# Graph attention softmax: carried values enter by one operation, score halves are added earlier

## The chip, the cores and the metric

The kernel runs on one core of a Trainium2 chip. The engines of the core are TensorE (PE in the profile), VectorE (DVE), ScalarE (ACT), GpSimd (POOL) and SyncE (SP), which issues most DMA transfers. The metric is the device time of one execution in microseconds; the time of a kernel is the median of its timed runs.

## The reference

Two graph layers over 50,000 nodes of 256 features and 25,000 edges, sorted by destination. The change lies in the attention weights of the first layer:

```python
e = leaky_relu(a_s[:, src] + a_d[:, dst], 0.2)     # 8 heads; edges and one self loop per node
m = segment_max(e_h, dst); ex = exp(e_h - m[dst])  # per head
alpha = ex / segment_sum(ex, dst)[dst]
out = segment_sum(h_h[src] * alpha[:, None], dst)
```

The second layer needs, per node, the sum of edge weights `deg = segment_sum(ew, col)` and `1/sqrt(deg)`, where the weight of an edge is `sigmoid(silu(edge_attr @ W1 + b1) @ W2 + b2)` and a self loop weighs 1. A segment is the run of edges with the same destination.

## The kernel before

The program is a row of blocks with a barrier between them: an edge and node stage, a softmax stage, the products of the first layer, its normalization, and two stages for the second layer. The change touches the first two.

**Edge stage** (lines 259 to 648). 49 blocks, each of 512 edges and 1,024 nodes. GpSimd gathers the rows of both ends of each edge; PE turns their difference and the destination rows around, and multiplies both by small vectors to get the scores. For float32 accuracy each operand is split into a high part (rounded by a copy) and a low part (the rest), so the vectors `v_diff` and `v_dst` have 32 columns: 8 heads times {self loop, edge} times {high, low}. The product, 32 rows of 512 scores, lands in PSUM bank 3; ACT copies all 32 rows to `sc` (`scores_out`, L616) and SP stores them in the table `scores`. The same block also projects 1,024 nodes: four times, PE turns 256 rows (L519), ACT makes the high part `xn_hi` (L600), DVE the low part `xn_lo` (L443, `node_low`), PE multiplies (L531 to L533) into banks 6 and 7, and DVE copies both banks to `nrow` (L453, `node_rows_out`). The next product that uses banks 6 and 7 waits for these copies.

The order on each engine is written out by hand and is strict. For DVE a block is `first` and then `second`; in `first` stand, one behind the other, `node_low(b, 0)`, the rows of the block before, `node_low(b, 1)`, `d_lo` (L462), the rows of quarter 0 (L453), `x_lo` (L467), `node_low(b, 2)`, the rows of quarter 1. On PE the product of quarter 1 (`node_product(b, 1)`) waits for the rows of quarter 0.

**Softmax stage** (lines 655 to 931). The edges of a head are cut into 14 pieces of 1,792 which lie on partitions: 8 heads give 112 partitions (`SP_ROWS`), and 14 more carry the edge weights of the second layer (the degree rows; `RP` is 126). DVE adds the high and low halves of the scores (L852), applies the leaky ReLU (L853) and takes the larger of self loop and edge (L855). Then `run_scan` runs four times: maximum forward, maximum backward, sum forward, sum backward. Each scans a piece from a neutral start (L830), sends the last value of each piece through PE to one partition, scans the 126 pieces there (L841), sends the carried values back (L843), and then scans all pieces once more from the carried value (L844). `same_p` and `same_n` tell whether an edge has the destination of the one before or after it; for the maximum they are made into penalties `pen_p` and `pen_n` by ACT (L793, L794). Between the second and the third run stand the exponentials on ACT (L803, L805) over 126 partitions; only after them SP loads the degree weights into rows 112 to 125 of `s_edge` (L747), and the third run waits for that.

Of the kernel before, what the change touches and what calls it, by code (L numbers as in the profile page):

```python
# [14 lines left out]
P = 128  # L15
N = 50000
E = 25000
D = 256
# [19 lines left out]
LAST_BASE = N - BLK  # L38
MEAN, DINV, SQ, LAST = D, D + 1, D + 2, D + 3
# [47 lines left out]
def build(nc, x, edge_index_cols, edge_dst_cols, edge_next_cols, dst_runs, edge_attr_t,  # L87
# [4 lines left out]
    scores = nc.dram_tensor("scores", (4 * H, EP), FP32).ap()  # L92
# [7 lines left out]
    with ctx:  # L100
# [30 lines left out]
        v_diff = sb("v_diff", [P, A, 4 * H], FP32R)  # L131
        v_dst = sb("v_dst", [P, A, 4 * H], FP32R)
# [55 lines left out]
        a_sps = sem("a_sps")  # L188
        a_ssb = sem("a_ssb")
# [10 lines left out]
        with ExitStack() as ph:  # L200
            vtmp = sb("vtmp", [P, A, H, 2], stack=ph)
            v_diff32 = sb("v_diff32", [P, A, 2 * H], stack=ph)
            v_dst32 = sb("v_dst32", [P, A, 2 * H], stack=ph)
# [18 lines left out]
            sc = sb("sc", [4 * H, 2, BLK], stack=ph)  # L222
# [8 lines left out]
            bias_bc = sb("bias_bc", [P, H * D], stack=ph)  # L231
# [26 lines left out]
            with nc.Block() as block:  # L258
# [28 lines left out]
                def _(sp):  # L287
# [5 lines left out]
                    sp.dma_start(bias_bc[:, :], bias_gat.rearrange("h d -> (h d)").partition_broadcast(P)).then_inc(s_bload, 16)  # L293
# [54 lines left out]
                def _(dve):  # L348
# [52 lines left out]
                    def prepare_scores():  # L401

                        dve.wait_ge(s_v_ps, 1)
                        link(nc.vector.tensor_copy(vtmp[:, :, :, :], bank[3][:, 0:2 * A * H]
                                                   .rearrange("p (a h s) -> p a h s", a=A, s=2)))
                        link(nc.vector.memset(v_diff32[:, :, :], 0.0))
                        link(nc.vector.tensor_copy(v_diff32[:, :, H:2 * H], vtmp[:, :, :, 0]))
                        for c in range(2):
                            link(nc.vector.tensor_tensor(v_dst32[:, :, c * H:(c + 1) * H], vtmp[:, :, :, 0], vtmp[:, :, :, 1],
                                                         ALU.add))  # L410
                        for v, v32 in ((v_diff, v_diff32), (v_dst, v_dst32)):
                            link(nc.vector.tensor_copy(v[:, :, 0:2 * H], v32[:, :, :]))
                            nc.vector.tensor_tensor(v[:, :, 2 * H:4 * H], v32[:, :, :], v[:, :, 0:2 * H].bitcast(FP32),
                                                    ALU.subtract).then_inc(s_v, 1)
# [68 lines left out]
                    node_rows_out(EB - 1, (EB - 1) % SL, (EB - 1) // SL, 3)  # L483

                @block.tensor
                def _(pe):
# [49 lines left out]
                    def turn(b, s, q):  # L536
# [35 lines left out]
                        to = bank[3][0:4 * H, :]  # L572
# [11 lines left out]
                def _(act):  # L584
# [28 lines left out]
                    def scores_out(b, s, q):  # L613
                        act.wait_ge(a_sps, b + 1)
                        wait_reuse(act, a_sout[s % 2], 32 * used_before(q, s))
                        nc.scalar.activation(sc[:, s % 2, :], bank[3][0:4 * H, :], ACT.Copy).then_inc(a_ssb, 1)  # L616
# [40 lines left out]
        s_pen = sem("s_pen")  # L657
        s_wot = sem("s_wot")
# [13 lines left out]
        s_carry = sem("s_carry")  # L672
        s_exp_in = sem("s_exp_in")
# [14 lines left out]
        with s_ph as ph:  # L688
# [8 lines left out]
            self_lo = sb("self_lo", [P, C], stack=ph)  # L697
            edge_lo = sb("edge_lo", [P, C], stack=ph)
# [32 lines left out]
            with nc.Block() as block:  # L731
                @block.sync
                def _(sp):
# [3 lines left out]
                    sp.dma_start(self_lo[0:SP_ROWS, :], scores[2 * H:3 * H, :].rearrange("h (k c) -> (h k) c", k=K)).then_inc(s_score_load, 16)  # L737
                    sp.dma_start(edge_lo[0:SP_ROWS, :], scores[3 * H:4 * H, :].rearrange("h (k c) -> (h k) c", k=K)).then_inc(s_score_load, 16)
# [7 lines left out]
                    hold(sp, s_exp, 2, sp_gate)  # L746
# [9 lines left out]
                def _(pool):  # L756
# [8 lines left out]
                    nc.gpsimd.memset(s_self[:, :], 0.0).then_inc(s_zeroed, 1)  # L765
# [24 lines left out]
                def _(act):  # L790
# [5 lines left out]
                    nc.scalar.activation(wpre[:, :], wpre[:, :], ACT.Exp, scale=-1.0).then_inc(s_wexp, 1)  # L796
                    nc.scalar.activation(w_hi[:, :, :], w_sb[:, :, :], ACT.Copy).then_inc(s_hi, 1)
# [5 lines left out]
                    nc.scalar.activation(s_edge[0:RP, :], run1[0:RP, :], ACT.Exp).then_inc(s_exp, 1)  # L803
                    act.wait_ge(s_exp_in, 2)
                    nc.scalar.activation(s_self[0:RP, :], work[0:RP, :], ACT.Exp).then_inc(s_exp, 1)  # L805
# [8 lines left out]
                def _(dve):  # L814
# [9 lines left out]
                    def run_scan(to, keep, data, flag, op, back):  # L824
# [19 lines left out]
                        link(nc.vector.tensor_tensor_scan(v(to), v(keep), v(data), carry[0:RP, 0:1], op, op1))  # L844
# [3 lines left out]
                    link(nc.vector.memset(ends[:, :], 0.0))  # L848

                    dve.wait_ge(s_score_load, 64)  # L850
                    for score, rest in ((s_self, self_lo), (s_edge, edge_lo)):
# [3 lines left out]
                    link(nc.vector.tensor_tensor(work[0:RP, :], s_self[0:RP, :], s_edge[0:RP, :], ALU.max))  # L855
                    dve.wait_ge(s_pen, 3)
                    run_scan(run1, pen_p, work, 2, ALU.add, False)
# [9 lines left out]
                    run_scan(run2, pen_n, run1, 3, ALU.add, True)  # L867
                    nc.vector.tensor_tensor(run1[0:RP, :], s_edge[0:RP, :], run2[0:RP, :], ALU.subtract).then_inc(s_exp_in, 1)
                    nc.vector.tensor_tensor(work[0:RP, :], s_self[0:RP, :], run2[0:RP, :], ALU.subtract).then_inc(s_exp_in, 1)
# [3 lines left out]
                    run_scan(run1, same_p, s_edge, 0, ALU.mult, False)  # L873
                    link(nc.vector.tensor_tensor(work[0:RP, :], run1[0:RP, :], same_n[0:RP, :], ALU.mult))
                    link(nc.vector.tensor_tensor(work[0:RP, :], run1[0:RP, :], work[0:RP, :], ALU.subtract))
                    run_scan(run1, same_n, work, 1, ALU.mult, True)
# [877 lines left out]
```

## Time and profile before

| | |
|---|---|
| timed runs, median (lowest to highest) | 3458.55 us (3449.05 to 3458.6) |
| profiled execution, its own time | 3461.0 us |
| its span | 3459.2 us |
| PE busy | 3010.9 us, 87% |
| DVE busy | 2559.4 us, 74% |
| ACT busy | 1810.1 us, 52% |
| POOL busy | 1933.8 us, 56% |

The span is cut by barriers, so a share over the whole says little: each stage has its own limit. The edge stage ends at about 738 us, the softmax stage at about 850 us. A row of the timeline gives start and length in us, the engine, the line of the kernel, the operation and its operands, and in brackets how long the engine had been idle before and which instruction of which engine ended that.

### The profile page before, as it was taken

Reading aid. Unit: us, or ns where it says so; the run is one execution under the profiler, and the core shown is the slowest. Engines: PE = TensorE matmul, PEld = TensorE weight load, DVE = VectorE, ACT = ScalarE, POOL = GpSimd, SP = SyncE. Lnnn points to the kernel's source line nnn. Section 1 sums busy time; section 2 is a strip of 40 time slices with the busy share of each in tenths; the row PEclk is TensorE's granted clock in tenths of the full one; section 3 lists DMA queues with packets and bytes.
Section 4 is the critical chain, followed back from the end, with each engine's and each line's share of the span. In section 5 each row is a group of like instructions: output and inputs, shape, how many; then the busy total and the mean of one; then the engine's idle time right before and its main releaser. Section 6 shows DMA issues by size and latency. Waiting matters only on the chain. (4 is left out here: it accounts for less than half of the span.)

```text
span 3459.2 us, 70049 instructions
## 1 busy us (share of the span) xinstructions
PE 3010.9 (87%) x16813; PEld 2414.8 (70%) x16813; DVE 2559.4 (74%) x6439; ACT 1810.1 (52%) x4341; POOL 1933.8 (56%) x1896
## 2 busy tenths in 40 slices
PE   6999999952999999999999938888874557999998
PEld 5777777731888888888888837777764555666665
DVE  5666666657677777777777739999994556888887
ACT  3777777741233223323323316666664555777777
POOL 6555555512255555555555554555547776777774
PEclk7999999975999999999999969999996778999999
DMA  6777777740022222222222128888877885777776
GB/s 215 264 267 275 271 270 268 267 134 30 26 66 66 58 66 67 58 66 66 57 66 67 51 92 298 303 295 293 295 256 196 229 231 178 217 218 217 220 217 195
DMA packets 264737, 604.55 MB, mean 175 GB/s; under 512 B 41097, under 2 KB 136850, under 8 KB 264550
## 3 DMA queue, kind: packets, MB, share of 16 engines
q1 hardware_dynamic: 198526, 464.76, 39.8%
q0 software_dynamic: 65856, 139.12, 14.6%
q8 instruction: 22, 0.36, 0.0%
q14 instruction: 37, 0.30, 0.0%
q10 hardware_dynamic: 296, 0.00, 0.0%
HBM read 409.45 MB, written 237.08 MB: 187 GB/s over the span
## 5 line engine op out<-in xcount | busy, mean ns | idle before, releaser
L1082 DVE SCALAR_TENSOR_TENSOR acc<-bank,beta_cols_sb,acc 128x256 f32<-128x256 f32 x1176 | 510.0, 478 | 327.2 <-PE bank L1148 310.9
L1146 PE MATMUL bank<-w_hi,hi 128*128 128x512 f32 x1568 | 615.1, 392 | 12.2 <-POOL lo L997 12.2
L1148 PE MATMUL bank<-w_hi,lo 128*128 128x512 f32 x1568 | 611.4, 390 | 0.0
L1147 PE MATMUL bank<-w_lo,hi 128*128 128x512 f32 x1568 | 611.0, 390 | 0.0
L1047 ACT ACTIVATE acc<-bank,beta_cols_sb 128x256 f32<-128x256 f32 x392 | 164.7, 473 | 656.3 <-PE bank L1148 646.9
L1600 POOL DMA_INDIRECT gin_e<-gcn_tab,lidx_e x392 | 399.7, 1020 | 160.7 <-issue 138.6
L1026 POOL DMA_INDIRECT node_tab<-grow,put_idx x196 | 195.8, 999 | 442.4 <-DVE put_idx L1126 388.8
L1621 PE MATMUL bank<-wc,rt_e 128*128 128x256 f32 x1568 | 404.9, 381 | 0.0
L1146 PEld LDWEIGHTS bank<-w_hi,hi 128*128 128x128 f32 x1568 | 295.0, 188 | 72.0 <-issue 12.4
L1148 PEld LDWEIGHTS bank<-w_hi,lo 128*128 128x128 f32 x1568 | 294.8, 188 | 61.3
L1147 PEld LDWEIGHTS bank<-w_lo,hi 128*128 128x128 f32 x1568 | 295.2, 188 | 59.6
L1316 PE MATMUL bank<-cwo_hi,rt_hi 128*128 128x256 f32 x784 | 245.4, 313 | 95.3 <-DVE rt_lo L1368 89.3
L279 POOL DMA_INDIRECT xs<-in_x,idx x196 | 197.4, 1007 | 214.8 <-issue 211.2
L1359 ACT ACTIVATE xo<-y,shift,rstd 128x256 f32<-128x256 f32 x392 | 221.8, 591 | 162.1 <-DVE shift L1408 162.1
L443 DVE TENSOR_TENSOR xn_lo<-bank,xn_hi 128x512 fp32r<-128x512 f32 x196 | 133.9, 683 | 203.2 <-ACT xn_hi L600 203.2
L1621 PEld LDWEIGHTS bank<-wc,rt_e 128*128 128x128 f32 x1568 | 268.3, 191 | 20.6
L531 PE MATMUL bank<-m_hi,xn_hi 128*128 128x258 f32 x784 | 240.6, 307 | 16.2 <-DVE nrow L453 16.1
L1282 POOL TENSOR_TENSOR xb<-xin,out_bias 128x1024 f32<-128x1024 f32 x98 | 233.4, 2381 | 22.9 <-issue 5.4
L1316 PEld LDWEIGHTS bank<-cwo_hi,rt_hi 128*128 128x128 f32 x784 | 153.5, 196 | 132.6 <-issue 132.4
L279 POOL DMA_INDIRECT xd<-in_x,idx x196 | 202.7, 1034 | 64.5 <-issue 52.6
L1444 POOL DMA_INDIRECT xr<-x_tab,idx_d x196 | 195.7, 999 | 73.9 <-issue 57.9
L1658 ACT ACTIVATE xo_e<-y_e,shift_e,rstd_e 128x256 f32<-128x256 f32 x392 | 230.3, 590 | 0.5 <-DVE shift_e L1707 0.5
(244 smaller groups left out, 7769.8 us busy)
## 6 DMA issues: line engine op xcount, KB each, us to landing
node_tab<-nrow SPq DMA_DIRECT2D x98, 520.0 KB, 3.8
rin<-node_tab SPq DMA_DIRECT2D x98, 520.0 KB, 5.4
x_tab<-xo SPq DMA_DIRECT2D x98, 520.0 KB, 3.4
xn<-in_x SPq DMA_DIRECT2D x98, 512.0 KB, 3.7
xin<-in_x SPq DMA_DIRECT2D x98, 512.0 KB, 6.2
x1in<-x_tab SPq DMA_DIRECT2D x98, 512.0 KB
out_x<-xo_e SPq DMA_DIRECT2D x98, 512.0 KB, 2.8
gcn_tab<-trow SPq DMA_DIRECT2D x49, 520.0 KB, 5.0
```

What stands on the lines that cost most here:

```text
L279: nc.gpsimd.indirect_dma_start(out=rows[:, s, t, :], out_offset=None, in_=x[:, :], in_offset=bass.IndirectOffsetOnAxis(ap=idx[:, s, c:c + ...
L531: nc.tensor.matmul(to, xn_hi[:, i % 2, k, a, :], m1_hi[:, a, :], start=a == 0, stop=False)
L1082: nc.vector.scalar_tensor_tensor(acc[:, t % 2, h, :], bank[n][:, h * D:(h + 1) * D], beta_cols_sb[:, 2 * n + h, bass.ds(u, 1)], acc[:, t % ...
L1146: nc.tensor.matmul(bank[n][:, :], hi[:, s, a, e], w_hi[:, a, w], start=a == 0, stop=False)
L1147: nc.tensor.matmul(bank[n][:, :], hi[:, s, a, e], w_lo[:, a, w], start=False, stop=False)
L1148: last = nc.tensor.matmul(bank[n][:, :], lo[:, s, a, e], w_hi[:, a, w], start=False, stop=a == A - 1)
L1282: nc.gpsimd.tensor_tensor(xb[:, s, :, :], xin[:, s, :, :], out_bias[:, :].unsqueeze(1).to_broadcast([P, TB, D]), ALU.add).then_inc(c_xb, 1)
L1316: nc.tensor.matmul(to, rt_hi[:, r % RT, a, :], cwo_hi[:, a, :], start=a == 0, stop=False)
L1359: nc.scalar.activation(xo[:, s, t, 0:D], y[:, s, t, :], ACT.Identity, bias=shift[:, s, t:t + 1], scale=rstd2[:, s, t:t + 1]).then_inc(c_fi ...
L1600: nc.gpsimd.indirect_dma_start(out=gin[:, s, t, :], out_offset=None, in_=gcn_tab[:, :], in_offset=bass.IndirectOffsetOnAxis(ap=lidx[:, s, ...
L1621: nc.tensor.matmul(bank[2 + r % 4][:, 0:D], rt[:, r % 4, a, :], wc[:, a, :], start=a == 0, stop=False)
L1658: nc.scalar.activation(xo[:, s, t, :], y[:, s, t, :], ACT.Identity, bias=shift[:, s, t:t + 1], scale=rstd[:, s, t:t + 1]).then_inc(e_fin, 1)
```

## The change

It has three parts. First, the two halves of a score are added in the edge stage: `v_diff` and `v_dst` get 48 columns (high halves in columns 0 to 15, zeros, low halves in 32 to 47), ACT copies only the high rows to `sc_hi`, and DVE adds the low rows, PSUM partitions 32 to 47, to it (`scores_sum`, between `node_low(b, 1)` and `d_lo`). The table of scores has 16 rows where it had 32, and the softmax stage loads two pieces where it loaded four and adds nothing. Second, the carried values enter by one `scalar_tensor_tensor`: an element takes the carried value if all elements from the piece's start up to it belong to the run that is carried in; that is `upto_p` and `upto_n`, two product scans made once, at the stage's start, and two penalties that ACT makes of them. Third, the exponentials and the subtractions before them work on 112 partitions, so the degree weights are loaded right after the maximum of self loop and edge (semaphore `s_maxed`). The bias of the preparation shares the buffer `d_t`.

```diff
+VR = 32 + 2 * H
...
-        v_diff = sb("v_diff", [P, A, 4 * H], FP32R)
+        v_diff = sb("v_diff", [P, A, VR], FP32R)
...
                         link(nc.vector.memset(v_diff32[:, :, :], 0.0))
+                        link(nc.vector.memset(v_dst32[:, :, :], 0.0))
...
+                    def scores_sum(b, s, q):
+                        dve.wait_ge(a_shi, b + 1)
+                        wait_reuse(dve, a_sout[s % 2], 32 * used_before(q, s))
+                        nc.vector.tensor_tensor(sc[:, s % 2, :], sc_hi[:, :], bank[3][32:VR, :], ALU.add).then_inc(a_ssb, 1)
...
                         node_low(b, 1)
+                        if not (isinstance(b, int) and b == 0):
+                            scores_sum(b - 1, (s - 1) % SL, q - (1 if s == 0 else 0))
                         dve.wait_ge(a_dhi, b + 1)
...
-                        nc.scalar.activation(sc[:, s % 2, :], bank[3][0:4 * H, :], ACT.Copy).then_inc(a_ssb, 1)
+                        nc.scalar.activation(sc_hi[:, :], bank[3][0:2 * H, :], ACT.Copy).then_inc(a_shi, 1)
...
-                    sp.dma_start(self_lo[0:SP_ROWS, :], scores[2 * H:3 * H, :].rearrange("h (k c) -> (h k) c", k=K)).then_inc(s_score_load, 16)
-                    sp.dma_start(edge_lo[0:SP_ROWS, :], scores[3 * H:4 * H, :].rearrange("h (k c) -> (h k) c", k=K)).then_inc(s_score_load, 16)
...
-                    hold(sp, s_exp, 2, sp_gate)
+                    hold(sp, s_maxed, 1, sp_gate)
                     sp.dma_start(s_edge[SP_ROWS:RP, :], edge_w.rearrange("p c -> (p c)").rearrange("(k c) -> k c", k=K)
...
                     nc.scalar.activation(wpre[:, :], wpre[:, :], ACT.Exp, scale=-1.0).then_inc(s_wexp, 1)
+                    act.wait_ge(s_upto, 1)
+                    nc.scalar.activation(upto_pen_p[0:RP, :], upto_p[0:RP, :], ACT.Identity, scale=HUGE, bias=huge_col[0:RP, 0:1]).then_inc(s_pen, 1)
+                    act.wait_ge(s_upto, 2)
+                    nc.scalar.activation(upto_pen_n[0:RP, :], upto_n[0:RP, :], ACT.Identity, scale=HUGE, bias=huge_col[0:RP, 0:1]).then_inc(s_pen, 1)
...
-                        link(nc.vector.tensor_tensor_scan(v(to), v(keep), v(data), carry[0:RP, 0:1], op, op1))
+                        link(nc.vector.scalar_tensor_tensor(to[0:RP, :], upto[0:RP, :], carry[0:RP, 0:1], to[0:RP, :], op, op1))
...
+                    nc.vector.tensor_tensor_scan(upto_p[0:RP, :], same_p[0:RP, :], same_p[0:RP, :], 1.0, ALU.mult, ALU.mult
+                                                 ).then_inc(s_upto, 1)
+                    nc.vector.tensor_tensor_scan(upto_n[0:RP, ::-1], same_n[0:RP, ::-1], same_n[0:RP, ::-1], 1.0, ALU.mult, ALU.mult
+                                                 ).then_inc(s_upto, 1)
...
-                        link(nc.vector.tensor_tensor(score[0:SP_ROWS, :], score[0:SP_ROWS, :], rest[0:SP_ROWS, :], ALU.add))
...
-                    dve.wait_ge(s_pen, 3)
-                    run_scan(run1, pen_p, work, 2, ALU.add, False)
+                    dve.wait_ge(s_pen, 5)
+                    run_scan(run1, pen_p, work, 2, ALU.add, False, upto_pen_p)
```

Three places show the new order of instructions. The line numbers of the changed kernel are higher than those of before by 3 to 23 here; brackets name the semaphores waited for. First DVE in a block of the edge stage, before (`bank` is a PSUM bank, `xn_lo` the low part of the nodes, `nrow` the node rows):

```order
L443 TENSOR_TENSOR xn_lo<-bank,xn_hi 128x512 [waits n_hi]
L462 TENSOR_TENSOR d_lo<-d_t,d_hi 128x1024 [waits a_dhi]
L453 TENSOR_TENSOR nrow<-bank,bgat 128x257 [waits n_ps,n_out0]
L453 TENSOR_TENSOR nrow<-bank,bgat 128x257 [waits n_ps]
L467 TENSOR_TENSOR x_lo<-bank,x_hi 128x512 [waits a_xhi]
```

and the same piece of the changed kernel:

```order
L447 TENSOR_TENSOR xn_lo<-bank,xn_hi 128x512 [waits n_hi]
L463 TENSOR_TENSOR sc<-sc_hi,bank 16x512 [waits a_sout1,a_shi]
L473 TENSOR_TENSOR d_lo<-d_t,d_hi 128x1024 [waits a_dhi]
L457 TENSOR_TENSOR nrow<-bank,bgat 128x257 [waits n_ps,n_out0]
L457 TENSOR_TENSOR nrow<-bank,bgat 128x257 [waits n_ps]
L478 TENSOR_TENSOR x_lo<-bank,x_hi 128x512 [waits a_xhi]
```

One addition of 16 x 512 has come in ahead of `d_lo` and so ahead of the node rows. Second DVE at the start of the softmax stage, before (`run` is the result of a scan, `pen_p` the penalty):

```order
L848 MEMSET ends 128x2
L852 TENSOR_TENSOR s_self<-s_self,self_lo 112x1792 [waits s_score_load,s_dve]
L853 SCALAR_TENSOR_TENSOR s_self<-s_self 112x1792 [waits s_dve]
L852 TENSOR_TENSOR s_edge<-s_edge,edge_lo 112x1792 [waits s_dve]
L853 SCALAR_TENSOR_TENSOR s_edge<-s_edge 112x1792 [waits s_dve]
L855 TENSOR_TENSOR work<-s_self,s_edge 126x1792 [waits s_dve]
L830 SCALAR_TENSOR_TENSOR run<-pen_p,work 126x1792 [waits s_pen,s_dve]
```

and in the changed kernel (scans are printed as SCALAR_TENSOR_TENSOR in both):

```order
L866 MEMSET ends 128x2
L867 SCALAR_TENSOR_TENSOR upto_p<-same_p 126x1792 [waits s_dve]
L869 SCALAR_TENSOR_TENSOR upto_n<-same_n 126x1792
L875 SCALAR_TENSOR_TENSOR s_self<-s_self 112x1792 [waits s_score_load,s_upto]
L875 SCALAR_TENSOR_TENSOR s_edge<-s_edge 112x1792 [waits s_dve]
L877 TENSOR_TENSOR work<-s_self,s_edge 126x1792 [waits s_dve]
L848 SCALAR_TENSOR_TENSOR run<-pen_p,work 126x1792 [waits s_pen,s_maxed]
```

Two scans stand ahead of the wait for the scores, and the two additions are gone. Third ACT at the start of the softmax stage in the changed kernel (`w_hi` is the high part of the weights, `wpre` the edge weights before the sigmoid); before, the two rows of `upto_pen` are missing and the rest is the same:

```order
L807 ACTIVATE pen_p<-same_p,huge_col 126x1792 [waits s_pen]
L808 ACTIVATE pen_n<-same_n,huge_col 126x1792
L810 ACT_TABLE_LOAD
L810 ACTIVATE wpre<-wpre 128x196 [waits s_pre_load]
L812 ACTIVATE upto_pen_p<-upto_p,huge_col 126x1792 [waits s_upto]
L814 ACTIVATE upto_pen_n<-upto_n,huge_col 126x1792 [waits s_upto]
L815 ACTIVATE w_hi<-w_sb 128x4096
```

The new penalties stand behind an instruction that waits for a transfer, and DVE's first scan of the maximum now waits for both of them.

## Rows read from the trace of the kernel before

**Rows 1.** Busy time by stretch (us): edge stage, softmax stage, a later stage.

```profile
core 0: us, PE busy (x) PEld busy (x) DVE busy (x) ACT busy (x) POOL busy (x), PEclk, DMA share, GB/s
100.00:740.00 640.00, 625.17 (x4198) 484.01 (x4195) 437.37 (x822) 473.09 (x1239) 339.07 (x338) 1.00 0.74 261
740.00:850.00 110.00, 15.18 (x56) 11.04 (x56) 80.78 (x65) 14.12 (x13) 25.71 (x16) 0.52 0.14 40
2100.00:2200.00 100.00, 82.21 (x611) 74.77 (x610) 98.18 (x325) 67.16 (x153) 51.52 (x58) 0.97 0.85 301
```

**Rows 2.** Waits of PE in the edge stage: us in total, times, longest.

```profile
PE bank L531 <- DVE nrow L453: 8.4, 42, 0.2
```

**Rows 3.** Timeline of DVE, one edge block: start us, us, line, operation, idle before.

```profile
404.54 0.69 DVE L443 TENSOR_TENSOR xn_lo<-bank,xn_hi 128x512 fp32r<-128x512 f32 x1 [1.27 <-ACT xn_hi L600]
405.15 1.22 DVE L462 TENSOR_TENSOR d_lo<-d_t,d_hi 128x1024 fp32r<-128x1024 f32 x1
406.28 0.75 DVE L453 TENSOR_TENSOR nrow<-bank,bgat 128x257 f32<-128x257 f32 x2
407.27 1.29 DVE L467 TENSOR_TENSOR x_lo<-bank,x_hi 128x512 fp32r<-128x512 f32 x2 [0.24 <-ACT x_hi L639]
...
409.08 0.75 DVE L453 TENSOR_TENSOR nrow<-bank,bgat 128x257 f32<-128x257 f32 x2
```

**Rows 4.** Timeline of PE, same block.

```profile
406.76 0.39 PE L531 MATMUL bank<-m_hi,xn_hi 128*128 128x258 f32 x1 [0.20 <-DVE nrow L453]
...
409.76 0.37 PE L531 MATMUL bank<-m_hi,xn_hi 128*128 128x258 f32 x1
```

**Rows 5.** Timeline of ACT, same block.

```profile
402.70 0.57 ACT L616 ACTIVATE sc<-bank 32x512 f32<-32x512 f32 x1
403.91 0.60 ACT L600 ACTIVATE xn_hi<-bank 128x512 fp32r<-128x512 f32 x1 [0.64 <-PE bank L519]
```

**Rows 6.** Timeline of DVE, softmax stage up to the second scan.

```profile
741.06 0.06 DVE L848 MEMSET ends<- 128x2 f32 x1
754.73 2.02 DVE L852 TENSOR_TENSOR s_self<-s_self,self_lo 112x1792 f32<-112x1792 f32 x1 [13.62 <-DMA edge_lo<-scores]
756.79 2.02 DVE L853 SCALAR_TENSOR_TENSOR s_self<-s_self 112x1792 f32<-112x1792 f32 x1
...
765.23 4.05 DVE L830 TENSOR_TENSOR_SCAN run<-pen_p,work 126x1792 f32<-126x1792 f32 x1
...
772.59 3.95 DVE L844 TENSOR_TENSOR_SCAN run<-pen_p,carry,work 126x1792 f32<-126x1792 f32 x1
```

**Rows 7.** DMA issues of the softmax stage: size, us to landing.

```profile
s_edge<-scores SPq DMA_DIRECT2D x1, 784.0 KB, 7.8
...
edge_w<-wpre SPq DMA_DIRECT2D x1, 98.0 KB, 1.6
```

**Rows 8.** Timeline of SyncE, DMA issues of a score load and the degree weights.

```profile
741.51 0.42 SPq L736 DMA_DIRECT2D s_edge<-scores  x1
...
779.07 0.33 SPq L744 DMA_DIRECT2D edge_w<-wpre  x1
795.62 0.33 SPq L747 DMA_DIRECT2D s_edge<-edge_w  x1
```

**Rows 9.** Timeline of ACT, softmax stage.

```profile
740.94 1.77 ACT L794 ACTIVATE pen_n<-same_n,huge_col 126x1792 f32<-126x1792 bf16 x1
...
754.85 0.37 ACT L796 ACTIVATE wpre<-wpre 128x196 f32<-128x196 f32 x1 [10.83 <-DMA wpre<-edge_pre]
...
793.84 1.70 ACT L805 ACTIVATE s_self<-work 126x1792 f32<-126x1792 f32 x1 [0.24 <-DVE work L869]
```

**Rows 10.** Timeline of DVE around the exponentials and the end of the stage.

```profile
798.10 3.89 DVE L830 TENSOR_TENSOR_SCAN run<-same_p,s_edge 126x1792 f32<-126x1792 bf16 x1 [4.29 <-DMA s_edge<-edge_w]
...
837.56 2.08 DVE L879 SCALAR_TENSOR_TENSOR run<-s_edge,gate_rows,run 126x1792 f32<-126x1792 f32 x1
```

More of the change, by code:

```diff
@@ L91, in build @@
     diff_t = nc.dram_tensor("diff_t", (EB, P, A * BLK), FP32).ap()
-    scores = nc.dram_tensor("scores", (4 * H, EP), FP32).ap()
+    scores = nc.dram_tensor("scores", (2 * H, EP), FP32).ap()
     edge_pre = nc.dram_tensor("edge_pre", (1, EP), FP32).ap()
@@ L188, in build @@
         a_sps = sem("a_sps")
+        a_shi = sem("a_shi")
         a_ssb = sem("a_ssb")
@@ L411, in prepare_scores @@
                         for v, v32 in ((v_diff, v_diff32), (v_dst, v_dst32)):
-                            link(nc.vector.tensor_copy(v[:, :, 0:2 * H], v32[:, :, :]))
-                            nc.vector.tensor_tensor(v[:, :, 2 * H:4 * H], v32[:, :, :], v[:, :, 0:2 * H].bitcast(FP32),
+                            link(nc.vector.tensor_copy(v[:, :, :], v32[:, :, :]))
+                            nc.vector.tensor_tensor(v[:, :, 32:VR], v32[:, :, 0:2 * H], v[:, :, 0:2 * H].bitcast(FP32),
                                                     ALU.subtract).then_inc(s_v, 1)
@@ L483, in _ @@
                     node_rows_out(EB - 1, (EB - 1) % SL, (EB - 1) // SL, 3)
+                    scores_sum(EB - 1, (EB - 1) % SL, (EB - 1) // SL)
                 @block.tensor
@@ L672, in build @@
         s_carry = sem("s_carry")
+        s_maxed = sem("s_maxed")
         s_exp_in = sem("s_exp_in")
@@ L763, in link @@
                         pool.wait_ge(s_pool, done[0])
-                    nc.gpsimd.memset(s_self[:, :], 0.0).then_inc(s_zeroed, 1)
+                    nc.gpsimd.memset(s_self[:, :], 1.0).then_inc(s_zeroed, 1)
                     link(nc.gpsimd.memset(ones[:, :], 1.0))
@@ L802, in _ @@
                     act.wait_ge(s_exp_in, 1)
-                    nc.scalar.activation(s_edge[0:RP, :], run1[0:RP, :], ACT.Exp).then_inc(s_exp, 1)
+                    nc.scalar.activation(s_edge[0:SP_ROWS, :], run1[0:SP_ROWS, :], ACT.Exp).then_inc(s_exp, 1)
                     act.wait_ge(s_exp_in, 2)
-                    nc.scalar.activation(s_self[0:RP, :], work[0:RP, :], ACT.Exp).then_inc(s_exp, 1)
+                    nc.scalar.activation(s_self[0:SP_ROWS, :], work[0:SP_ROWS, :], ACT.Exp).then_inc(s_exp, 1)
                     act.wait_ge(s_mean, 1)
@@ L822, in link, with run_scan @@
                         dve.wait_ge(s_dve, done[0])
-                    def run_scan(to, keep, data, flag, op, back):
+                    def run_scan(to, keep, data, flag, op, back, upto):
                         v = (lambda t: t[0:RP, ::-1]) if back else (lambda t: t[0:RP, :])
@@ L848, in _ @@
                     link(nc.vector.memset(ends[:, :], 0.0))
-                    dve.wait_ge(s_score_load, 64)
-                    for score, rest in ((s_self, self_lo), (s_edge, edge_lo)):
-                        link(nc.vector.tensor_tensor(score[0:SP_ROWS, :], score[0:SP_ROWS, :], rest[0:SP_ROWS, :], ALU.add))
+                    nc.vector.tensor_tensor_scan(upto_p[0:RP, :], same_p[0:RP, :], same_p[0:RP, :], 1.0, ALU.mult, ALU.mult
+                                                 ).then_inc(s_upto, 1)
+                    nc.vector.tensor_tensor_scan(upto_n[0:RP, ::-1], same_n[0:RP, ::-1], same_n[0:RP, ::-1], 1.0, ALU.mult, ALU.mult
+                                                 ).then_inc(s_upto, 1)
+                    dve.wait_ge(s_upto, 2)
+                    dve.wait_ge(s_score_load, 32)
+                    for score in (s_self, s_edge):
                         link(nc.vector.scalar_tensor_tensor(score[0:SP_ROWS, :], score[0:SP_ROWS, :], SLOPE,
                                                             score[0:SP_ROWS, :], ALU.mult, ALU.max))
-                    link(nc.vector.tensor_tensor(work[0:RP, :], s_self[0:RP, :], s_edge[0:RP, :], ALU.max))
-                    dve.wait_ge(s_pen, 3)
-                    run_scan(run1, pen_p, work, 2, ALU.add, False)
+                    nc.vector.tensor_tensor(work[0:RP, :], s_self[0:RP, :], s_edge[0:RP, :], ALU.max).then_inc(s_maxed, 1)
+                    dve.wait_ge(s_maxed, 1)
+                    dve.wait_ge(s_pen, 5)
+                    run_scan(run1, pen_p, work, 2, ALU.add, False, upto_pen_p)
                     dve.wait_ge(s_wts, 16 * len(w_loads))
```

34 lines of the change are left out of this document (19 added, 15 removed).

## The prediction, made before the changed kernel was run

> **What bounds the kernel now.** I read the profile by stage first, then the waits of the engine that is full in each stage, then the timelines of one block. The split by stretch [rows 1] shows two different machines. In the edge stage PE is busy 625.17 of 640 us, 98%, at a granted clock of 1.00 (2.4 GHz); everything else has room. In the softmax stage DVE is busy 80.78 of 110 us and PE 15: there each step of DVE waits for the one before, so what DVE saves the stage saves.
>
> The edge stage has one wait of PE that returns [rows 2]: 42 times in 590 us, once per block of some 14 us, the product of quarter 1 (L531) waits 0.2 us for DVE's `nrow`. The timelines show why [rows 3 to 5]. ACT makes `xn_hi` at 403.91, as soon as PE has turned the rows; DVE starts `xn_lo` at 404.54 on its release, then `d_lo` at 405.15, then `nrow` at 406.28, two copies in 0.75 us, the first done after about 0.4; PE starts at 406.76. So for 2.2 us in each block the path runs PE, ACT, DVE, PE, and DVE has no gap between 404.54 and that copy. Whatever is put between `xn_lo` and `nrow` moves PE, and PE has no slack to give it back: that is the only wait of PE between 150 and 740 us.
>
> **The change part by part, edge stage.** The addition `scores_sum` stands exactly there. Its other sides cost nothing: the wait for ACT's copy is over by then (the copy in its place ended at 402.70 + 0.57 = 403.27, 1.3 us before `xn_lo` starts [rows 5]), the copy has half the rows but the same 512 elements, so the same time, and the store halves. PE's matmuls take 48 columns of weights for 32 under the same 512 columns of data, which I count as zero.
>
> No row shows the addition itself. The nearest is `xn_lo`, also a two-operand operation of 512 float32 elements, one of them from PSUM: 0.69 us long, but the next starts after 405.15 - 404.54 = 0.61, so consecutive operations overlap by 0.08 us [rows 3]; `d_lo` is 1.22 long and its successor starts after 1.13, an overlap of 0.09. Low end: the addition overlaps like these, 0.61 us. But it differs in one thing from every vector operation around it: it reads PSUM from partition 32, they from partition 0. If the overlap is lost where the starting partition changes, it is lost twice per block, going in (behind `xn_lo`) and coming out (`nrow`, the next one that reads PSUM, behind `d_lo`): 0.61 + 0.08 + 0.09 = 0.78. High end: where a semaphore makes a DVE operation wait for the end of its predecessor, it starts 0.04 after that end (754.73 + 2.02 against 756.79 [rows 6]); with that gap twice, 0.86. I take 0.78, since 0.61 is read only from pairs that start on the same partitions, and the end of the predecessor is the next point that the rows offer.
>
> The Trainium skill ("VectorE: DVE Perf Modes", section "Two Vector instructions with no wait between them") says that an instruction of which an input starts in another group of 32 partitions than the last input read from the same memory starts only when all earlier Vector instructions have finished. By that the cost is the 0.78, without it the 0.61, and the sum below comes to +18 or to +10; no row here shows a change of starting partition.
>
> Blocks 1 to 48 have the addition ahead of `d_lo`, so 48 x 0.78 = +37.4 us. After the stall the rest of DVE's block shifts by less than PE's (`x_lo` had waited 0.24 for ACT anyway), so the product of quarter 2, whose copy starts at 409.08 for a start of PE at 409.76, gets no new wait [rows 3, 4]. In block 48 the last addition stands behind the last node rows, which ACT and a store must follow anyway: zero, at most 0.7.
>
> Preparation: one more memset, and a memset and two copies three times as wide, on DVE ahead of the first block. A memset of 2 columns takes 0.06 and its gap 0.04 [rows 6]; a column costs about 1 ns (0.61 us for 512 [rows 3]), so the new memset is 0.2 and three times 64 more columns are 0.2: +0.4 us, an estimate (0.2 to 0.6).
>
> **Softmax stage.** (a) The scores. DVE waits until 754.73 for the last of four loads [rows 6]. The second load was issued at 741.51 [rows 8] and landed 7.8 us later [rows 7], at 749.3, with the two others queued behind it. With two loads DVE starts at about 749.4: -5.3 us. What fills the gap are the two new scans: from 741.12 they take 2 x 3.9 us (a scan with bf16 input takes 3.89 [rows 10]) and end at 748.95. They are hidden by 0.4 us; without that wait they would cost 7.8.
>
> (b) The two additions go: each takes 2.06 from start to start (754.73 to 756.79 [rows 6]): -4.1 us.
>
> (c) Four second scans of 3.95 [rows 6] become an operation with two tensors and a scalar per partition; L879 has this form at the same size and takes 2.08 [rows 10]: 4 x 1.87 = -7.5 us. A scan costs about twice a plain pass, so replacing it is worth half of it.
>
> (d) The third run starts at 798.10, on the landing of the degree weights [rows 10], which SP issued at 795.62 after the exponentials [rows 8]. The store that it needs was issued at 779.07 and lands in 1.6 [rows 7, 8], so with `s_maxed` the load goes out near 781 and is there long before. Next in line is the second exponential, which ends at 793.84 + 1.70 = 795.54 [rows 9]: -2.5 us. Fewer partitions in the exponentials save nothing, as an operation's time goes by its elements per partition (112 and 126 partitions both take 2.02 to 2.08 [rows 6, 10]).
>
> (e) The new wait: the first scan of the maximum needs all penalties. ACT has the edge weights loaded at 754.85, right behind the fourth score load [rows 9]; two loads fewer bring that to about 749.6. Then 0.3 for the exponential and 2 x 1.75 for the new penalties: 753.4. DVE arrives at 749.4 + (765.23 - 756.79) - 2.06 = 755.8 [rows 6]. Hidden by 2.4 us, zero; if the load came as late as now, ACT would end at 758.7 and DVE would lose 2.9. The large copy `w_hi` moves 3.5 us back on ACT, but by less than the scores move forward.
>
> Softmax: -5.3 - 4.1 - 7.5 - 2.5 = -19.4 us.
>
> **Sum.** +37.4 + 0.4 - 19.4 = +18.4 us. The profiled execution took 3461.0 us itself, so 3479.4; that execution stands 2.45 us above the median of the timed runs, 3458.55, so for a median about 3477 us. The ends of the unknown terms: 48 x 0.61 + 0.2 - 19.7 = +9.8, and 48 x 0.86 + 0.6 - 16.5 = +25.4.
>
> **The rivals.** First, the overlap stays: 0.61 per block, 48 x 0.61 = 29.3, +0.4 - 19.4 = +10.3, that is 3469. For it: all overlaps in the rows are whole. Against it: none of them changes its starting partition.
>
> Second, the other side: PE's wait does not grow, because the pace of the blocks is set elsewhere, by the gathers and stores (DMA engines busy 0.74 of the edge stage [rows 1]). Then the addition falls into time that is lost anyway, and only -19.0 is left: 3440. The point from which it decides: if 0.40 of the 0.78 us is absorbed in each block, the change is not slower. For it speaks the DMA share; against it, that PE waits for no transfer in the whole stretch [rows 2].
>
> Third, the longer stall costs clock as well. PE's busy share in the edge stage falls from 0.977 to about 625/677 = 0.92. A later stage with a share of 0.82 has a granted clock of 0.97 [rows 1], part of its time at 1.2 GHz. Between the two, about 0.99, or 1% of 677: +7 more, 3484. Against it: the stall is one microsecond in fourteen.
>
> Fourth, the softmax stage gives less: (c) does not do what it says, since no row has this operation with a bf16 first operand, or (e) loses its cover: 3 to 7.5 us less, 3480 to 3485.
>
> **How the numbers follow.** Forecast 0.55, overlap kept 0.22, PE's wait absorbed 0.08, clock 0.10, less from softmax 0.05. A measurement can tell about 0.3%, 10.4 us, from no change: the runs of before lie 10 us apart. Slower by more than that: 0.52 of the forecast, 0.10 of the kept overlap (its centre lies on the line), and the last two: 0.77. Within: 0.03, and 0.12 of the kept overlap: 0.15. Faster: 0.08. The range for 8 in 10 reaches from the kept overlap with some scatter to the clock case: 3463 to 3488. The likeliest case alone: 3471 to 3484.
>
> **What would show it.** In the profile after: PE's wait for `nrow` at the product of quarter 1 grows from 0.2 to about 1.0 us, once per block, and the edge stage ends 37 us later; DVE's `sc` starts at the end of `xn_lo` and `nrow` at the end of `d_lo`, without overlap (with overlap the kept case holds). In the softmax stage the first ReLU starts about 8.3 us after `ends`, the four new operations take 2.08 each, the third run starts on ACT and not on a DMA, and the stage is 19 us shorter. The forecast is wrong if PE's wait stays at 0.2, if the scores still land 13 us in, or if DVE waits for ACT ahead of the first scan.

## The result, and the profile after

The changed kernel takes 3472.11 us (median of six runs, 3470.48 to 3479.33), the kernel before, run beside it, 3456.05 (3449.05 to 3458.6). The ratio is 1.0052 with a 95% interval of 1.0039 to 1.0064: slower by 0.5%, or 13 to 22 us. The profiled execution took 3470.48 us itself, with a span of 3468.7.

The two halves of the change pull against each other, as the rows below show one after the other. First PE in the edge stage: busy time by stretch (us, the columns of [rows 1]), then its waits.

```profile
100.00:740.00 640.00, 595.62 (x3998) 465.50 (x3998) 443.61 (x825) 449.58 (x1174) 345.51 (x337) 1.00 0.73 250
```

```profile
PE bank L543 <- DVE nrow L457: 41.3, 40, 1.0
```

PE has lost 29.55 us of its 625.17 busy us in the same 640 [rows 1], at an unchanged clock of 1.00. The wait of [rows 2] has grown from 0.2 to 1.0 us, and it is still the only wait that PE's row of this view shows. The timeline of DVE in one block of the changed kernel says why (start us, us, line, operation, idle before), with PE's row beside it. The last fence is the next `d_lo` of the kernel before, behind the one of [rows 3].

```profile
406.10 0.69 DVE L447 TENSOR_TENSOR xn_lo<-bank,xn_hi 128x512 fp32r<-128x512 f32 x1 [1.11 <-ACT xn_hi L612]
406.82 0.68 DVE L463 TENSOR_TENSOR sc<-sc_hi,bank 16x512 f32<-16x512 f32 x1
407.43 1.21 DVE L473 TENSOR_TENSOR d_lo<-d_t,d_hi 128x1024 fp32r<-128x1024 f32 x1
408.67 0.76 DVE L457 TENSOR_TENSOR nrow<-bank,bgat 128x257 f32<-128x257 f32 x2
...
422.16 1.21 DVE L473 TENSOR_TENSOR d_lo<-d_t,d_hi 128x1024 fp32r<-128x1024 f32 x1
```

```profile
409.15 0.39 PE L543 MATMUL bank<-m_hi,xn_hi 128*128 128x258 f32 x1 [1.03 <-DVE nrow L457]
```

```profile
419.05 1.22 DVE L462 TENSOR_TENSOR d_lo<-d_t,d_hi 128x1024 fp32r<-128x1024 f32 x1
```

Read the starts, not the lengths. From `xn_lo` to `nrow` were 406.28 - 404.54 = 1.74 us [rows 3]; now they are 408.67 - 406.10 = 2.57, so 0.83 more, and PE's wait grew by just that, 1.03 - 0.20 [rows 4]. From one `d_lo` to the next are 422.16 - 407.43 = 14.73 us; before they were 419.05 - 405.15 = 13.90 in the steady part of the stage, so the pace of the block has grown by the whole 0.83. And `sc` starts 0.72 after `xn_lo`, which is 0.69 long; `nrow` starts 1.24 after `d_lo`, 1.21 long. Each waits out its predecessor and 0.03 more. In [rows 3] the operation behind `xn_lo` started after 0.61 and `nrow` 1.13 after `d_lo`.

Then DVE in the softmax stage, from the first memset to the last product; the first fence is the kernel before, the second the changed kernel.

```profile
739.15 0.06 DVE L846 MEMSET huge_col<- 128x1 f32 x1 [4.30 <-PEq L258]
...
848.76 0.36 DVE L894 TENSOR_TENSOR beta_cols_sb<-beta_cols_sb,inv_d 128x196 f32<-128x196 f32 x1
```

```profile
775.33 0.06 DVE L864 MEMSET huge_col<- 128x1 f32 x1 [3.46 <-PEq L261]
775.74 1.55 DVE L865 MEMSET s_edge<- 128x1792 f32 x1 [0.35 <-issue]
777.24 0.06 DVE L866 MEMSET ends<- 128x2 f32 x1
777.35 3.89 DVE L867 TENSOR_TENSOR_SCAN upto_p<-same_p 126x1792 bf16<-126x1792 bf16 x1
781.16 3.87 DVE L869 TENSOR_TENSOR_SCAN upto_n<-same_n 126x1792 bf16<-126x1792 bf16 x1
786.36 2.02 DVE L875 SCALAR_TENSOR_TENSOR s_self<-s_self 112x1792 f32<-112x1792 f32 x1 [1.33 <-DMA s_edge<-scores]
...
792.53 3.89 DVE L848 TENSOR_TENSOR_SCAN run<-pen_p,work 126x1792 f32<-126x1792 f32 x1
...
799.55 2.08 DVE L862 SCALAR_TENSOR_TENSOR run<-upto_pen_p,carry,run 126x1792 f32<-126x1792 f32 x1
...
819.30 3.89 DVE L848 TENSOR_TENSOR_SCAN run<-same_p,s_edge 126x1792 f32<-126x1792 bf16 x1 [1.76 <-ACT s_self L823]
...
826.27 2.08 DVE L862 SCALAR_TENSOR_TENSOR run<-upto_p,carry,run 126x1792 f32<-126x1792 bf16 x1
...
865.85 0.36 DVE L917 TENSOR_TENSOR beta_cols_sb<-beta_cols_sb,inv_d 128x196 f32<-128x196 f32 x1
```

The first memset stands at 775.33; before it stood at 739.15, so the edge stage ends 36.2 us later. From `ends` to the last product are now 865.85 - 777.24 = 88.61 us; before, from 741.06 [rows 6], the same product started at 848.76, which is 107.70. The stage is 19.1 us shorter. The sum of the two is +17.1 us.

The spans of the two profiled executions differ by less, 3468.7 - 3459.2 = 9.5 us. Two rows of GpSimd in the changed kernel show where: the entry of the node stage behind the softmax's weighted sums, and the first gather of the stage behind that.

```profile
2079.79 0.15 POOL L1299 MEMSET xo<- 128x64 f32 x1 [8.28 <-POOLq L995]
...
2609.14 1.08 POOL L1467 DMA_INDIRECT xr<-x_tab,idx_d  x1 [14.85 <-DVE idx_d L1477]
```

At the first the changed kernel is 16.9 us behind (2062.89 before), at the second 9.0 (2600.16 before): a stage that the change doesn't touch took 529.3 us for 537.3. It varies by itself: in the six kernels below it takes 527.2, 526.6, 533.0, 537.9, 528.2 and 531.5 us with the same code. The profiled execution of before, at 3461.0 us, was longer than all the timed runs beside it, and that of after was the shortest of its six. So the place of the loss is read from the stages of the two traces, and its size from the timed runs.

### The profile page after: what moved, and what is told of

It reads as the page before. It is cut to its first block and busy times, and to the rows that moved or that the text cites. A ratio compares the mean times of both kernels' runs of the same rounds, so it can differ in the third digit from the quotient of the medians.

```text
span 3468.7 us, 70147 instructions
## 1 busy us (share of the span) xinstructions
PE 2999.9 (86%) x16813; PEld 2405.7 (69%) x16813; DVE 2579.7 (74%) x6489; ACT 1814.4 (52%) x4343; POOL 1935.1 (56%) x1896
## 3 DMA queue, kind: packets, MB, share of 16 engines
q0 software_dynamic: 65856, 139.12, 14.5%
```

## The experiments

Two questions were open on the edge stage. Why does the addition cost 0.83 us and not 0.61: because it starts in another partition (it reads PSUM from 32, its neighbours from 0), or because DVE here has a semaphore between the operations? And is it the addition as such that costs, or its place? The kernel before was timed again beside the experiments, at 3455.47 us (e1 to e4) and 3455.84 us (e5, e6), so their medians can be set beside that of the changed kernel.

**e1, the addition in DVE's gap.** In the timeline of after, DVE is idle for 1.11 us ahead of `xn_lo`. The addition goes there; everything else stays.

```diff
                         node_low(b, 0)
                         if not (isinstance(b, int) and b == 0):
                             node_rows_out(b - 1, (s - 1) % SL, q - (1 if s == 0 else 0), 3)
-                        node_low(b, 1)
                         if not (isinstance(b, int) and b == 0):
                             scores_sum(b - 1, (s - 1) % SL, q - (1 if s == 0 else 0))
+                        node_low(b, 1)
```

> The changed kernel with one edit: the addition of the score halves stands ahead of node_low(b, 1) instead of behind it, where DVE sat idle for 1.1 us in each block. Theory (place: the addition costs because it lies between xn_lo and nrow, on the path PE, ACT, DVE, PE): PE's wait for nrow falls from 1.03 back to 0.20 us in each block, the edge stage ends some 38 us earlier, softmax stays at its 19 us gain, so about 3436 us, 0.6% under the kernel before and 1.0% under the changed kernel. Rival (amount: it is the added DVE work per block or the pace of stores and gathers, wherever it stands): the wait moves or stays, about 3472 us.

Measured: 3432.51 us, ratio to before 0.9937 (0.9925 to 0.995). DVE in one block, and PE's wait:

```profile
401.62 0.75 DVE L457 TENSOR_TENSOR nrow<-bank,bgat 128x257 f32<-128x257 f32 x2
402.40 0.68 DVE L463 TENSOR_TENSOR sc<-sc_hi,bank 16x512 f32<-16x512 f32 x1
403.63 0.69 DVE L447 TENSOR_TENSOR xn_lo<-bank,xn_hi 128x512 fp32r<-128x512 f32 x1 [0.55 <-ACT xn_hi L612]
404.23 1.22 DVE L473 TENSOR_TENSOR d_lo<-d_t,d_hi 128x1024 fp32r<-128x1024 f32 x1
405.37 0.75 DVE L457 TENSOR_TENSOR nrow<-bank,bgat 128x257 f32<-128x257 f32 x2
```

```profile
405.84 0.39 PE L543 MATMUL bank<-m_hi,xn_hi 128*128 128x258 f32 x1 [0.20 <-DVE nrow L457]
```

The addition is as long as before and still starts only behind its predecessor (401.62 + 0.75 = 402.37), but it ends 0.55 us ahead of ACT's `xn_hi`, for which DVE waits anyway. From `xn_lo` to `nrow` are 1.74 us again, PE waits 0.20 again, a block takes 13.89 us, and the edge stage ends at 737.96. So the place costs 37 us (775.33 - 737.96), the operation nothing, as the theory of the place said (0.20 us, some 38 us earlier).

**e2, the low rows by ACT.** The addition stays in its place with the same size, but ACT copies the low rows, so that DVE reads PSUM from partition 0.

```diff
-                        nc.vector.tensor_tensor(sc[:, s % 2, :], sc_hi[:, :], bank[3][32:VR, :], ALU.add).then_inc(a_ssb, 1)
+                        nc.vector.tensor_tensor(sc[:, s % 2, :], sc_hi[:, :], bank[3][0:2 * H, :], ALU.add).then_inc(a_ssb, 1)
...
-                        nc.scalar.activation(sc_hi[:, :], bank[3][0:2 * H, :], ACT.Copy).then_inc(a_shi, 1)
+                        nc.scalar.activation(sc_hi[:, :], bank[3][32:VR, :], ACT.Copy).then_inc(a_shi, 1)
```

> The changed kernel with the halves swapped: ACT copies the low rows, PSUM partitions 32 to 47, and DVE adds the high rows, which start at partition 0 like everything else DVE reads; place, size and waits of the addition are the same. Theory (changed starting partition): the addition starts 0.61 us after xn_lo instead of 0.72 and nrow 1.13 after d_lo instead of 1.24, PE's wait is 0.81 instead of 1.03, 48 times 0.22 is 10.6 us less, about 3462 us. Rival (the two gaps come from the waits for semaphores ahead of these instructions): 0.72 and 1.24 stay, about 3472 us.

Measured: 3461.65 us, ratio 1.0019 (1.001 to 1.0028), 10.5 us under the changed kernel. DVE in one block:

```profile
403.54 0.69 DVE L447 TENSOR_TENSOR xn_lo<-bank,xn_hi 128x512 fp32r<-128x512 f32 x1 [1.08 <-ACT xn_hi L612]
404.14 0.67 DVE L463 TENSOR_TENSOR sc<-sc_hi,bank 16x512 f32<-16x512 f32 x1
404.74 1.21 DVE L473 TENSOR_TENSOR d_lo<-d_t,d_hi 128x1024 fp32r<-128x1024 f32 x1
405.88 0.74 DVE L457 TENSOR_TENSOR nrow<-bank,bgat 128x257 f32<-128x257 f32 x2
```

```profile
406.34 0.39 PE L543 MATMUL bank<-m_hi,xn_hi 128*128 128x258 f32 x1 [0.79 <-DVE nrow L457]
```

The distances are 0.60, 0.60 and 1.14 where the changed kernel has 0.72, 0.61 and 1.24: both overlaps are back, with the same semaphores and the same operands otherwise. PE waits 0.79 for 1.03, a block takes 14.48 us for 14.73, and the edge stage ends at 766.37 for 775.33. Between 60 and 700 us the other blocks of the two traces show the same distances to 0.01 us. The starting partition is the cause; the theory of the semaphores falls. The Trainium skill's rule in "VectorE: DVE Perf Modes", section "Two Vector instructions with no wait between them", is that an instruction of which an input starts in another group of 32 partitions than the last one read from the same memory starts only when all earlier Vector instructions have finished. The timelines of before, after and e2 agree: 0.72 and 1.24 us behind operations of 0.69 and 1.21 where the group changes, 0.60 to 0.61 and 1.13 to 1.14 where it doesn't.

**e3, the softmax edits alone.** The edge stage and the four score loads with their two additions are those of before; the one-operation entry of the carried values, the penalties, the exponentials and the early load are those of after. The core of what goes back, from the changed kernel:

```diff
-                        if not (isinstance(b, int) and b == 0):
-                            scores_sum(b - 1, (s - 1) % SL, q - (1 if s == 0 else 0))
...
-                        nc.scalar.activation(sc_hi[:, :], bank[3][0:2 * H, :], ACT.Copy).then_inc(a_shi, 1)
+                        nc.scalar.activation(sc[:, s % 2, :], bank[3][0:4 * H, :], ACT.Copy).then_inc(a_ssb, 1)
...
-                    for score in (s_self, s_edge):
+                    for score, rest in ((s_self, self_lo), (s_edge, edge_lo)):
+                        link(nc.vector.tensor_tensor(score[0:SP_ROWS, :], score[0:SP_ROWS, :], rest[0:SP_ROWS, :], ALU.add))
```

> The kernel before with the softmax part alone: carried values by one operation, exponentials without the degree rows; scores keep their 32 rows, four loads and the two additions in the softmax stage, and the edge stage is that of before. Theory (the softmax terms are 4 x 1.87 and 2.5 us, and the new scans hide behind the score loads): edge stage unchanged, softmax stage 10.0 us shorter, about 3446 us. Rival (the two new scans or the new penalties are not hidden): 2 to 8 us of it lost, 3448 to 3454 us.

Measured: 3447.73 us, ratio 0.9977 (0.9969 to 0.9986), 7.7 us under before. DVE at the start and end of the stage:

```profile
741.22 0.06 DVE L859 MEMSET ends<- 128x2 f32 x1
...
754.10 2.02 DVE L868 TENSOR_TENSOR s_self<-s_self,self_lo 112x1792 f32<-112x1792 f32 x1 [5.10 <-DMA edge_lo<-scores]
...
837.94 0.36 DVE L911 TENSOR_TENSOR beta_cols_sb<-beta_cols_sb,inv_d 128x196 f32<-128x196 f32 x1
```

From `ends` to the last product are 96.72 us, 11.0 under before, where the theory gave 10.0. Of the 11.0, 0.8 is an earlier landing of the scores (754.10 - 741.22 = 12.88 us after `ends`, 13.67 before), so the edits are worth 10.2. The timed gain of 7.7 us alone would lie as near to the rival's 3448 as to the theory's 3446. The other 8.1 of the 19.1 belong to the two loads and two additions, which are bought with the addition in the edge stage. The two new scans lie wholly in the wait for the scores, which lasts another 5.10 us behind them.

**e4, the rows of quarter 0 ahead of `d_lo`.** On top of e1, to see what bounds the edge stage once the wait of [rows 2] is gone altogether.

```diff
                         node_low(b, 1)
+                        node_rows_out(b, s, q, 0)
                         dve.wait_ge(a_dhi, b + 1)
                         nc.vector.tensor_tensor(d_lo[:, :, :], d_t[:, s % 2, :, :], d_hi[:, :, :].bitcast(FP32), ALU.subtract
                                                 ).then_inc(a_dlo, 1)
-                        node_rows_out(b, s, q, 0)
```

> Like e1_sum_early, and d_lo stands behind the node rows of quarter 0 instead of ahead of them, so that on the path from PE through ACT and DVE back to PE only xn_lo and the copy are left. Theory (that path sets the pace of a block): PE's wait for nrow, 0.20 us by the modelled ends and 0.43 by the weight loads, goes; 48 x 0.43 is 20 us, about 3416 us, 1.2% under the kernel before. Rival (d_lo or x_lo, now later, make PE wait at the score products, or PE's own work is the pace): between 0 and 10 us under e1_sum_early, 3426 to 3437 us.

Measured: 3424.2 us, ratio 0.9906 (0.9892 to 0.9921). That is 8.3 us under e1, where the theory gave 20, and inside the rival's 0 to 10; the edge stage ends at 728.04, a block takes 13.68 us, 0.21 less where 0.43 was expected. PE's row of waits is empty, but its weight loads still wait for `nrow` (PEld, the engine row of the weight load):

```profile
PEld bank L543 <- DVE nrow L457: 10.3, 41, 0.3
```

```profile
402.95 0.42 PEld L531 LDWEIGHTS bank<-ident,xn 128*128 128x128 f32 x4 [0.86 <-issue]
403.62 0.19 PEld L543 LDWEIGHTS bank<-m_hi,xn_hi 128*128 128x128 f32 x1 [0.25 <-DVE nrow L457]
```

Once per block, ahead of the product of quarter 2, the first weight load waits 0.25 us for `nrow` of quarter 1, which now stands behind `d_lo` and the two `x_lo`. The rival was right that another wait follows; it sits one quarter on.

**e5, `x_lo` behind the rows of quarter 1.** On top of e4.

```diff
-                        dve.wait_ge(a_xhi, b + 1)
-                        for a in range(A):
-                            last = nc.vector.tensor_tensor(x_lo[:, a, :], bank[a][:, :], x_hi[:, a, :].bitcast(FP32), ALU.subtract)
-                        last.then_inc(a_xlo, 1)
                         node_low(b, 2)
                         node_rows_out(b, s, q, 1)
+                        dve.wait_ge(a_xhi, b + 1)
+                        for a in range(A):
+                            last = nc.vector.tensor_tensor(x_lo[:, a, :], bank[a][:, :], x_hi[:, a, :].bitcast(FP32), ALU.subtract)
+                        last.then_inc(a_xlo, 1)
```

> Like e4_rows_first, and x_lo stands behind the node rows of quarter 1, so that neither of the two wide low parts lies ahead of a copy that PE waits for. Theory (in e4_rows_first the wait moved one quarter on: PE waits 0.25 us at the product of quarter 2 for rows that stand behind x_lo): that wait goes too, 48 x 0.2 is 10 us, about 3414 us. Rival (PE's own work is the pace by now, or the later x_lo and the later difference of the next block make it wait): 0 to 3 us under e4_rows_first or above it, 3421 us and more.

Measured: 3409.71 us (3407.95 to 3411.61), ratio 0.9866 (0.9851 to 0.9881): the fastest of all, 46 us under before and 62 under the changed kernel. Busy time between 100 and 700 us:

```profile
100.00:700.00 600.00, 600.00 (x4118) 477.06 (x4116) 455.18 (x845) 456.35 (x1208) 345.87 (x337) 1.00 0.80 273
```

PE is busy all 600 us at a clock of 1.00, no wait for `nrow` is left on PE or its weight loads, and a block takes 13.42 us. In the changed kernel PE was busy 558.72 of the same 600. The edge stage ends at 717.23, 10.8 us ahead of e4, near the 10 that the theory gave. The medians lie 14.5 us apart; what the rest is was not followed up, but the node stage alone differs by 9.7 us between the two profiled executions. By PE's row of the profile, what is left in this stage is PE's own work; its weight loads still wait twice per block for `xn_lo`, under matmuls that keep PE busy.

**e6, the addition behind the rows of quarter 0.** The changed kernel with the addition in a third place, where it stands ahead of `x_lo` and no longer between `xn_lo` and `nrow`.

```diff
                         node_low(b, 1)
-                        if not (isinstance(b, int) and b == 0):
-                            scores_sum(b - 1, (s - 1) % SL, q - (1 if s == 0 else 0))
...
                         node_rows_out(b, s, q, 0)
+                        if not (isinstance(b, int) and b == 0):
+                            scores_sum(b - 1, (s - 1) % SL, q - (1 if s == 0 else 0))
```

> The changed kernel with the addition behind the node rows of quarter 0, ahead of x_lo, instead of ahead of d_lo. Theory (only what lies between xn_lo and the rows that PE waits for next costs): PE's wait at the product of quarter 1 is back at 0.20 us; the addition takes the 0.24 us in which x_lo waited for ACT and pushes x_lo and the rows of quarter 1 back by about 0.5, of which PE has 0.26 in hand at the product of quarter 2, so 0.2 to 0.3 us a block of a new wait there: 3442 to 3450 us, between e1_sum_early and the changed kernel. Rival (any addition on DVE costs its full 0.6 to 0.8 us): about 3472 us.

Measured: 3447.14 us, ratio 0.9976 (0.9966 to 0.9986); a block takes 14.20 us. The waits between 150 and 740 us:

```profile
PEld bank L543 <- DVE nrow L457: 29.3, 82, 0.4
PE bank L543 <- DVE nrow L457: 8.4, 42, 0.2
```

PE's wait at quarter 1 is back at 0.2 us, and the weight loads now wait for `nrow` twice per block, up to 0.4 us; one of the two was there in the kernel before (21 times in 300 us, 0.4 at most), the other is new. In this place the addition costs 0.30 us per block (14.20 - 13.90), in the changed kernel 0.83, in DVE's gap nothing. The same 0.68 us has three prices, by what waits behind it.

## Why the prediction held, and where its terms were off

**The addition, 0.78 us per block.** The mechanism is the one forecast: the addition lies between `xn_lo` and `nrow`, both overlaps go, PE pays all of it. Its size was a little low. The term counted the lost overlaps and let each successor start at the end of its predecessor; the rows show 0.03 us more at each of the two places, 0.83 in all. The 0.04 of [rows 6] that the prediction kept for its upper end of 0.86 was the nearer reading.

**48 times.** 48 x 0.83 would be 39.8 us, and the stage ends 36.2 us later. The blocks at the stage's start make the difference: the first `d_lo` starts at 44.88 (45.53 before), and the third interval between two `d_lo` is 14.70 us where it was 15.71. The other 45 intervals carry 0.83 each, 37.5 us. So the term came near its total of 37.4 because a price that was 0.05 too low was counted on three intervals too many: two errors that cancelled by luck. The start of the stage varies without the change, too: in e3, whose blocks are those of before, the third interval is 15.19 us, and in the experiments the first `d_lo` starts anywhere between 43.75 and 46.92. The reason was not followed up.

**PE's only wait, and no slack.** The first reading of the profile was too narrow here, though the term on the addition doesn't suffer from it. It went by PE's own row; the weight loads of the same product waited twice as long in the kernel before (between 300 and 600 us):

```profile
PEld bank L531 <- DVE nrow L453: 9.1, 21, 0.4
```

With the waits for `nrow` gone from both rows, in e5, a block takes 13.42 us where e1 takes 13.89 with the same products on PE. A stage in which PE was busy 98% still had 0.47 us per block to give.

**Preparation, +0.4.** From the first copy of the score vectors (L404, now L407) to the first `df` DVE took 37.05 - 35.40 = 1.65 us before, and the same piece takes 37.43 - 35.33 = 2.10 now: +0.45. The start of `df` by itself doesn't show it: in the experiments it lies anywhere between 36.36 and 38.50.

**PE's wait absorbed (3440).** Fell: the pace of the block moved by the whole 0.83 us. The DMA share of 0.74 that spoke for it did not set the pace: in e5 it is 0.80, at a shorter block.

**Overlap kept (3469).** Fell by the timelines of after and of e2. Its time, 3469, is only 3 us from the median, but it was reckoned from 3458.55; as a difference it is +10.3, a little under the measured 13 to 22. What decides is not the time but the start of `sc`.

**Clock (3484).** Fell: 1.00 in the edge stage, with PE busy 595.62 of 640.

**Softmax (a), -5.3.** The first ReLU starts 786.36 - 777.24 = 9.12 us after `ends`, not 8.3: -4.6. This is the landing of the second load, which was taken from one execution [rows 7]. In e1, e2, e4, e5 and e6 the same distance is 8.34, 8.48, 8.00, 8.44 and 8.17 us; the forecast lies in the middle of those, and the profiled execution of after had a late one.

**(b), -4.1.** From the first operation on the scores to the first scan were 765.23 - 754.73 = 10.50 us [rows 6], now 792.53 - 786.36 = 6.17: -4.3.

**(c), -7.5.** All four new operations take 2.08 us, with a bf16 first operand too.

**(d), -2.5.** The third run starts on ACT's second exponential, 1.76 us idle where the DMA had cost 4.29 [rows 10].

**(e), 0.** ACT ends the penalties 2.4 us ahead of the scan, as the next rows of ACT show; the scan starts at 792.53.

```profile
786.45 0.37 ACT L810 ACTIVATE wpre<-wpre 128x196 f32<-128x196 f32 x1 [6.25 <-DMA wpre<-edge_pre]
786.72 1.77 ACT L812 ACTIVATE upto_pen_p<-upto_p,huge_col 126x1792 f32<-126x1792 bf16 x1
788.40 1.77 ACT L814 ACTIVATE upto_pen_n<-upto_n,huge_col 126x1792 f32<-126x1792 bf16 x1
```

788.40 + 1.77 = 790.17, 2.36 us ahead. The cover held although both ends came later than forecast, as the loads that ACT and DVE wait for stand one behind the other in SyncE's queue.

**The sum.** At the end of the edge stage the changed kernel is 36.2 us behind, preparation included (forecast 37.4 + 0.4), and the softmax stage gives 19.1 back (forecast 19.4): +17.1 at the stage's end for +18.4. The nearness of the 19.1 is partly luck: terms (a) to (d) measure 18.9, the small operations of the last section take 0.5 back, and 0.7 that no term named comes from the first run, up to its second pass (7.02 us for 7.36), and from the last operation with the gates to the last product (10.79 for 11.20). The forecast of 3477 us was set on a median of before that stood at 3458.55 after three runs; after six it is 3456.05, and the difference of the medians is 16.1 us. What the prediction had no term for is the scatter of the node stage, 8 us between the two profiled executions; it is as large as half the effect, and only the timed runs average it out.

## What to carry to other kernels

On an engine that another one waits for, an operation is priced by what stands behind it: find the gap in which that engine itself waits, and put the new work there; the same 0.68 us cost 0.83, 0.30 or nothing per block by its place. A saving in one stage that is paid for in a loop of another has to be multiplied by the loop's count first: the loads and additions that were worth 8 us once were bought at 48 x 0.83. And once a wait is gone, look at the weight loads too: the next wait can stand there while PE's own row of waits is empty.

## What the runs showed of the hardware

**A changed starting partition costs twice on DVE.** An addition of 16 rows that reads PSUM from partition 32, between operations that read from 0, starts 0.72 us after its predecessor for 0.60, and the next one to read PSUM starts 1.24 after its own for 1.14, although an operation without PSUM (`d_lo`) stands between. With the shift of the pair in front and behind, a block loses 0.25 us (14.73 for 14.48), some 11 us over the stage.

**ACT loses an overlap by it as well.** In e2 ACT's copy of the 16 rows from partition 32 takes 0.59 us, in the changed kernel from partition 0 it takes 0.57. But it starts later behind `d_hi`. The changed kernel, then e2:

```profile
403.48 1.07 ACT L640 ACTIVATE d_hi<-d_t 128x1024 fp32r<-128x1024 f32 x1
404.42 0.57 ACT L628 ACTIVATE sc_hi<-bank 16x512 f32<-16x512 f32 x1
```

```profile
400.93 1.07 ACT L640 ACTIVATE d_hi<-d_t 128x1024 fp32r<-128x1024 f32 x1
402.03 0.59 ACT L628 ACTIVATE sc_hi<-bank 16x512 f32<-16x512 f32 x1
```

The distance is 1.08 to 1.10 us in the blocks of e2 where the copy follows `d_hi`, so the copy waits out the 1.07; in the other kernels it is 0.94 or 0.95. Between the rows 0 to 15 and 32 to 47 nothing else differs for ACT. Here it costs the block nothing, because ACT waits for PE behind it; whether the way back to partition 0 costs too, that wait hides.

**DVE and GpSimd beside each other.** Between the first and the second run of the changed kernel DVE has small operations of 196 elements. The first three took 0.36, 0.36 and 0.26 us before; now, with GpSimd at work on `bc_rest` at the same time, they are longer. DVE, then GpSimd:

```profile
801.67 0.44 DVE L883 TENSOR_TENSOR more<-dst_c,nxt_c 128x196 f32<-128x196 int32 x1
802.14 0.71 DVE L884 SCALAR_TENSOR_TENSOR scatter_to<-more,dst_c 128x196 int32<-128x196 f32 x1
802.89 0.34 DVE L888 TENSOR_SCALAR wpre<-wpre 128x196 f32<-128x196 f32 x1
```

```profile
799.75 2.14 POOL L790 CAST bc<-bc_one 1x256 bf16<-1x256 f32 x1 [0.18 <-POOL bet_bc L787]
801.98 0.66 POOL L791 TENSOR_TENSOR bc_rest<-bc_one,bc 1x256 f32<-1x256 f32 x1
802.70 0.41 POOL L792 CAST bc<-bc_rest 1x256 bf16<-1x256 f32 x1
```

The cast of GpSimd, 0.41 us the second time, took 2.14 beside DVE's operation of 1,792 elements (799.55 to 801.63). In e3 that operation of DVE falls beside the second cast, and there the second takes 2.07 and the first 0.39. All six experiments show the same 0.44, 0.71 (once 0.72) and 0.34 on DVE. On DVE it costs the stage 0.5 us, and the prediction had it nowhere: what was moved forward on DVE met work that had been elsewhere. That GpSimd is the cause is read from what runs at the same time; no run tried it by itself.
